# Pixel spectra on two 64-column tiles of TensorE, real parts below and imaginary parts above

## The chip, the cores and the metric

One core of a Trainium2 chip. The metric is device time in microseconds (us) of one launch. Engines: TensorE (PE for matmuls, PEld for weight loads), VectorE (DVE), ScalarE (ACT), GpSimd (POOL) and SyncE (SP), which issues transfers. TensorE writes to PSUM; VectorE and ScalarE copy from there to SBUF. An address in both is a partition (128 of them) and an offset.

## The reference, cut to what matters

```python
x = x + L0(groupnorm(x))      # 3x3 convolution, plus a product with 16x16 kept frequencies
x = x + L1(groupnorm(x))      # convolution by 10x10 transforms, below; x is (16, 64, 128, 128), fp32

# L1, M_TILE = 8, N = 10, PAD = 1
tiles = xp[:, :, 8 rows apart, 8 columns apart, 10 x 10]     # 16 x 16 tiles of each channel
Xre, Xim = t2d(tiles, None, FWD, 1.0)                        # the pixel spectra
Yre = einsum('blixy,oixy->bloxy', Xre, w_re) - einsum('blixy,oixy->bloxy', Xim, w_im)
Yim = einsum('blixy,oixy->bloxy', Xre, w_im) + einsum('blixy,oixy->bloxy', Xim, w_re)
out, _ = t2d(Yre, Yim, INV, 1 / N); out = out[..., 1:9, 1:9]
```

The input is real, so 50 of the 100 frequencies (`SLOTS`) hold all, each with a real and an imaginary part; `PX` = 100 values per tile before and after the transform.

## The kernel before, in words

The 16 images are worked off one after the other, two to a trip of a hardware loop; parts of the next image's first layer run between. An image lies in SBUF as 128 partitions: channels 0 to 63 of the upper half of the picture on the lower partitions, of the lower half on the upper ones (`h` = 0, 1). Order on TensorE per image (`image` of the tensor block): `coefficients` (L903), `convolve` (L919 to L925, with `rows_dft`, L846, of the next image put between its fills), `columns_dft` (L864), then the second layer: `pixels_and_spectra` of tile group 0, `products` (L975) of group 0, `pixels_and_spectra` of group 1, `transpose` (L1001), `products` of group 1 with the first half's inverses (L1022), `transpose`, and the second half's inverses with the next image's filter between (L880, L889).

`pixels_and_spectra` is the stage that changes. A group is 64 tiles of each half picture, in 16 fills of four. In fill n:
- VectorE's `gather` (L556) copies eight tiles at a time into the buffer `tb`;
- TensorE transposes four tiles (L948): 128 partitions (half, channel) x 100 pixels become 100 partitions x 128 in PSUM bank `ps`;
- ScalarE copies that to `px` (L750);
- TensorE multiplies (L961): `px`, 128 columns of it, is the stationary operand, `fwd` with 100 columns (50 real, 50 imaginary) the moving one; out come 128 partitions (half, channel) x 100 in PSUM, four tiles to a bank. One fill goes to each bank of a pair `pw[r]`; transposes of fill n+1 are issued ahead of the spectra of fill n;
- after every second fill the pair `pw[r]` is copied to `spec`, the stationary operand of `products`. `spec` has (real or imaginary, channel) on its partitions and (frequency, half, tile) along the free axis, so real and imaginary parts and the halves change places: the copy goes in pieces of 64 partitions, one for each half and part. VectorE (`spectra`, L575) takes all four pieces of an even pair and the two of the upper half of an odd pair; ScalarE (L763) takes the other two of an odd pair.

TensorE's order is written out by hand, and semaphores carry the counts: `t1_full`, `t1_done` (transposes written, copied), `px_used` (spectra written, one increment per fill), `fw_even`, `fw_odd_upper`, `fw_odd_lower` (pairs copied). VectorE gathers the buffer for the pair after next before it copies the present pair. Between the groups it works off `statistics` (L444) of the next image. `products` of a group waits for all copies of that group; `transpose` does not, but ScalarE's casts for it (L791) stand behind ScalarE's copies. GpSimd's sums for the next image (L391) wait for the group's last transpose.

An fp32 matmul shows as two loads and two matmuls in the profile, a transpose as one of each. `rows_dft` (L846) has a stationary operand of 32 columns and puts its four outputs of a block on four 32-partition strips of one bank; all other matmuls of the kernel use 100 or 128 columns.

Of the kernel before, what the change touches and what calls it, by code (L numbers as in the profile page):

```python
# [8 lines left out]
C, H, W = 64, 128, 128  # L9
P = 128  # L10
# [6 lines left out]
PX = N_FREQ * N_FREQ  # L17
SLOTS = PX // 2
# [9 lines left out]
T1_FILLS = PAIRS // GRP // 4  # L28
FW_FILLS = T1_FILLS // 2
FQ_FILLS = -(-SLOTS // 4)  # L30
# [115 lines left out]
def conv_preact_kernel(nc, x, p_w, q_w, cw0, cw1, w_mix, conv_b, bias, c_ident, c_ident16, c_gmean, c_fwd,  # L146
# [11 lines left out]
    with ctx:  # L158
        def sb(name, shape, dt=f32):
            return ctx.enter_context(nc.sbuf_tensor(name, shape, dt))  # L160

        def sem(name):
            return ctx.enter_context(nc.semaphore(name))
# [8 lines left out]
        spec = s_x[:, 0:SLOTS * P].rearrange("p (f t) -> p f t", t=P)  # L172
# [22 lines left out]
        px = [sb(f"px{r}", [P, 4 * P]) for r in range(2)]  # L195
        ident, ident16 = sb("ident", [P, P]), sb("ident16", [P, P], f16)
        gmean, fwd, inv = sb("gmean", [P, P]), sb("fwd", [P, PX]), sb("inv", [P, 2 * KEPT], f16)
# [11 lines left out]
        pw = [ctx.enter_context(nc.psum_tensor(f"pw{b}", [P, 2, 512], f32)) for b in range(2)]  # L209
# [30 lines left out]
        px_used = sem("px_used")  # L240

        fw_even, fw_odd_upper, fw_odd_lower = sem("fw_even"), sem("fw_odd_upper"), sem("fw_odd_lower")
        fq_full, fq_done = sem("fq_full"), sem("fq_done")
# [4 lines left out]
        T1_ALL, FW_ALL, FQ_ALL = GRP * T1_FILLS, GRP * FW_FILLS, GRP * FQ_FILLS  # L248
# [7 lines left out]
        def upto(it, u, per_image, k=0):  # L256


            return it * (U * per_image) + (u * per_image + k)
# [173 lines left out]
        def _(dve):  # L433
# [27 lines left out]
            def variance(it, u, n):  # L461
                dve.wait_ge(stat_mean, upto(it, u, 4, 2 * n + 2))
                dve.tensor_scalar(sm[n][:, 4:5], ps[0][:, 0:1], EPS, None, ALU.add).then_inc(v_ready, 1)
# [19 lines left out]
            def constant_term(it, u):  # L483

                link(scale(it, u, 0))
                dve.tensor_scalar(dcs[0:C, :], sm[0][0:C, 8:9], float(H * W), None, ALU.mult).then_inc(norm_ready, 1)
# [57 lines left out]
            def gather(it, u, n):  # L544

                th, tw = 8 * n // TILES, 8 * n % TILES
                if n >= 2:

                    dve.wait_ge(t1_full, upto(it, u, T1_ALL, 2 * (n - 1)))
                last = th == HALF // M_TILE - 1  # L550
                dve.wait_ge(xn_ready, upto(it, u, 2, 2 if last else 1))
                need = min(HALF, M_TILE * th + M_TILE + 1)
                band = min(b for b in range(len(BANDS)) if BANDS[b] >= need)
                if band:
                    dve.wait_ge(pool_step, upto(it, u, POOL, BOX_STEPS + band))
                dve.tensor_copy(tb[n % 2].rearrange("p (t y x) -> p t y x", t=8, y=N_FREQ),  # L556
                                windows(M_TILE * th, M_TILE * tw)).then_inc(tb_ready, 1)

            def spectra(it, u, grp, more):


                for n in range(FW_FILLS):
                    k = grp * FW_FILLS + n
                    if more and grp and n == 2:
                        constant_term(it, u + 1)
                    if k + 2 < TB_ALL:
                        gather(it, u, k + 2)
                    dve.wait_ge(px_used, upto(it, u, T1_ALL, 2 * (k + 1)))
                    if n == 0 and grp > 0:
                        dve.wait_ge(fq_full, upto(it, u, FQ_ALL, grp * FQ_FILLS))  # L570
                    for h in ((1,) if n % 2 else (0, 1)):
                        src = pw[n % 2][C * h:C * h + C, :, 0:4 * PX].rearrange("p b (t v f) -> p v f b t", v=2, f=SLOTS)
                        for v in range(2):
                            dst = spec[C * v:C * v + C, :, 64 * h + 8 * n:64 * h + 8 * n + 8].rearrange("p f (b t) -> p f b t", b=2)
                            ins = dve.tensor_copy(dst, src[:, v])  # L575
                    ins.then_inc(fw_odd_upper if n % 2 else fw_even, 1)
                    if more and grp and n == 0:
                        variance(it, u + 1, 0)
# [22 lines left out]
            def image(it, u, more):  # L601
# [3 lines left out]
                gather(it, u, 0)  # L605
                gather(it, u, 1)
                spectra(it, u, 0, more)
                if more:
                    statistics(it, u + 1)
# [59 lines left out]
        def _(act):  # L669
            def root(it, u, n):  # L670
                act.wait_ge(v_ready, upto(it, u, 2, n + 1))
                act.activation(sm[n][:, 5:6], sm[n][:, 4:5], ACT.Sqrt).then_inc(sd_ready, 1)
# [67 lines left out]
            def pixels_and_spectra(it, u, grp, more):  # L740
                for n in range(T1_FILLS + 1):
                    if more and grp and n == 5:
                        root(it, u + 1, 0)
                    if n < T1_FILLS:
                        k = grp * T1_FILLS + n
                        act.wait_ge(t1_full, upto(it, u, T1_ALL, k + 1))
                        if k >= 2:

                            act.wait_ge(px_used, upto(it, u, T1_ALL, k - 1))
                        act.copy(px[n % 2][0:PX, :], ps[2 + n % 2][0:PX, :]).then_inc(t1_done, 1)  # L750

                    if n < 4:
                        continue
                    m = (n // 4) * 2 - 1
                    k = grp * FW_FILLS + m
                    if n % 4 == 0:
                        act.wait_ge(px_used, upto(it, u, T1_ALL, 2 * (k + 1)))
                        if m == 1 and grp > 0:
                            act.wait_ge(fq_full, upto(it, u, FQ_ALL, grp * FQ_FILLS))
                    for v in (range(2) if n == T1_FILLS else range(n % 4, n % 4 + 1) if n % 4 < 2 else ()):  # L760
                        src = pw[1][0:C, :, 0:4 * PX].rearrange("p b (t v f) -> p v f b t", v=2, f=SLOTS)
                        dst = spec[C * v:C * v + C, :, 8 * m:8 * m + 8].rearrange("p f (b t) -> p f b t", b=2)
                        ins = act.copy(dst, src[:, v])  # L763
                        if v == 1:
                            ins.then_inc(fw_odd_lower, 1)

            def products(it, u, grp):
                for n in range(FQ_FILLS):
# [66 lines left out]
        def _(pe):  # L835
            def mean(it, u, n, j):

                pe.wait_ge(stat_ready, upto(it, u, 4, 2 * n + j + 1))
                pe.matmul(ps[1 - j][:, 0:1], gmean[:, :], sm[n][:, 0:1] if j == 0 else sm[n][:, 3:4],
                          start=True, stop=True).then_inc(stat_mean, 1)  # L840
# [95 lines left out]
            def pixels_and_spectra(it, u, grp, more):  # L936

                for n in range(T1_FILLS + 1):
                    if more and grp and n == 2:
                        mean(it, u + 1, 0, 1)  # L940
                    if n < T1_FILLS:
                        k = grp * T1_FILLS + n
                        if k >= 2:
                            pe.wait_ge(t1_done, upto(it, u, T1_ALL, k - 1))
                        pe.wait_ge(tb_ready, upto(it, u, TB_ALL, k // 2 + 1))
                        for j in range(4):
                            tile = tb[(k // 2) % 2][:, PX * (4 * (k % 2) + j):PX * (4 * (k % 2) + j) + PX]
                            ins = pe.transpose(ps[2 + n % 2][0:PX, P * j:P * j + P], tile, ident[:, :])  # L948
                        ins.then_inc(t1_full, 1)
                    if n >= 1:  # L950
                        m = n - 1
                        k = grp * FW_FILLS + m // 2
                        if m % 2 == 0 and k >= 2:

                            for done in ((fw_odd_upper, fw_odd_lower) if k % 2 else (fw_even,)):
                                pe.wait_ge(done, upto(it, u, FW_ALL // 2, k // 2))
                        if m == 0 and grp == 1:
                            pe.wait_ge(fq_done, upto(it, u, FQ_ALL, FQ_FILLS))
                        pe.wait_ge(t1_done, upto(it, u, T1_ALL, grp * T1_FILLS + m + 1))
                        for j in range(4):  # L960
                            ins = pe.matmul(pw[(m // 2) % 2][:, m % 2, PX * j:PX * j + PX],  # L961
                                            px[m % 2][:, P * j:P * j + P], fwd[:, :], start=True, stop=True)
                        ins.then_inc(px_used, 1)

            def products(it, u, grp, inverses=False):
# [154 lines left out]
```

## Time and profile before

| | us |
|---|---|
| median of 3 runs | 3019.52 (3014.94 to 3023.0) |
| the profiled execution | 3014.87 |
| its span, first to last instruction | 3013.1 |
| granted clock of TensorE, mean | 0.931 |

The profile is that of one execution; the span is what its instructions cover, and the rest lies ahead of the first and behind the last. A granted clock of 1.00 is 2.4 GHz and 0.50 is 1.2 GHz.

### The profile page before, as it was taken

The numbers are of one execution on the slowest core, as the hardware profiler recorded it, in microseconds if no ns is written. First come the engines' busy times: TensorE is split into PE (matmuls) and PEld (weight loads), VectorE is DVE, ScalarE is ACT, GpSimd is POOL, SyncE is SP. The second block draws the span as 40 slices with busy tenths as digits, with TensorE's granted clock in tenths as the row PEclk, the third lists the DMA queues.
The fourth block names the chain that finished last, engine by engine and source line by source line (L and its number), as shares of the span: only waits on it lengthen the run. The fifth ranks groups of instructions, "written<-read, shape, count | busy, mean of one in ns | idle before, by whom it ended". The sixth has DMA issues, their size and how long they took to land.

```text
span 3013.1 us, 63593 instructions
## 1 busy us (share of the span) xinstructions
PE 2572.1 (85%) x22592; PEld 2069.3 (69%) x22592; DVE 2160.2 (72%) x3741; ACT 1299.1 (43%) x2177; POOL 1038.0 (34%) x1542
## 2 busy tenths in 40 slices
PE   3498997989988899798988989799897989989887
PEld 1377685876858678485876858668585776858676
DVE  2577776777767767687777777677786777777765
ACT  1145352453626345263452535435263452535434
POOL 4417143171512516134171432616224171432610
PEclk9799998999989989899898999999998899999998
DMA  7040603315051330603315051240603306051202
GB/s 226 23 90 9 161 2 104 67 41 128 5 143 24 82 88 9 162 2 96 74 31 140 2 133 37 65 106 6 164 2 87 83 9 161 2 133 30 57 1 57
DMA packets 145215, 213.94 MB, mean 71 GB/s; under 512 B 6500, under 2 KB 138212, under 8 KB 138468
## 3 DMA queue, kind: packets, MB, share of 16 engines
q1 hardware_dynamic: 137728, 134.24, 18.8%
q0 software_dynamic: 5408, 73.67, 9.9%
q8 instruction: 202, 3.31, 0.5%
q10 hardware_dynamic: 1732, 1.54, 0.2%
q14 instruction: 145, 1.19, 0.1%
HBM read 142.31 MB, written 67.11 MB: 70 GB/s over the span
## 4 chain that ended last, share of the span: by engine, by line
PE 66%; DVE 11%; issue 9%; POOL 8%; DMA 3%; ACT 3%; DVEq 0%; POOLq 0%; ACTq 0%; SPq 0%
PE pw L961 14%; PE pw L975 12%; PE ps L948 7%; PE ps L919 7%; PE ps L920 6%; PE ps L1022 5%; POOL g L377 5%; PE pw L846 3%; DVE u L587 2%; DMA xh<-in_x_dram 2%; DVE s_x L575 2%; PE ps L903 2%; PE pw L889 2%; PE ps L1001 2%; POOL carry L271 2%
## 5 line engine op out<-in xcount | busy, mean ns | idle before, releaser
L271 POOL TENSOR_TENSOR carry<-carry 16x1 f32<-16x1 f32 x624 | 210.7, 338 | 1663.0 <-DVE sm L474 888.5
L961 PE MATMUL pw<-fwd,px 128*128 128x100 f32 x4096 | 549.5, 280 | 12.2 <-DVE s_x L575 7.1
L575 DVE COPY s_x<-pw 64x400 f32<-64x400 f32 x768 | 440.0, 573 | 143.0 <-PE pw L961 134.8
L961 PEld LDWEIGHTS pw<-fwd,px 128*128 128x128 f32 x4096 | 513.7, 197 | 25.1 <-ACT px L750 12.5
L524 DVE TENSOR_TENSOR xr<-ps,xr 64x512 f32<-64x512 f32 x512 | 352.6, 689 | 155.4 <-PE ps L925 150.1
L377 POOL TENSOR_SCALAR g<-xr,sm 64x512 f32<-64x512 f32 (+2 forms) x544 | 437.8, 805 | 22.9
L975 PE MATMUL pw<-wf,s_x 128*128 128x128 f32 x3200 | 409.2, 285 | 29.8 <-DVE s_x L575 29.8
L750 ACT COPY px<-ps 100x512 f32<-100x512 f32 x512 | 298.4, 586 | 280.7 <-PE ps L948 278.0
L975 PEld LDWEIGHTS pw<-wf,s_x 128*128 128x128 f32 x3200 | 383.8, 198 | 32.4 <-ACT s_x L763 28.3
L948 PE MATMUL ps<-ident,s_x 128*100 128x128 f32 x2048 | 322.7, 286 | 52.4 <-DVE s_x L556 52.4
L780 ACT COPY u<-pw 128x512 f32<-128x512 f32 (+1 forms) x416 | 235.5, 570 | 257.2 <-PE pw L975 257.2
L1001 PE MATMUL ps<-ident,u 128*100 128x128 f32 x2048 | 286.0, 279 | 62.5 <-DVE u L587 54.0
L444 DVE BATCH_NORM_STATS2 st<-xr 128x6 f32<-128x512 f32 x512 | 316.4, 678 | 23.1 <-DMA xr<-in_x_dram 22.1
L587 DVE TENSOR_TENSOR u<-ps,u 100x512 f16<-100x512 f32 x512 | 316.8, 682 | 8.2 <-ACT u L791 8.2
L791 ACT CAST u<-ps 100x512 f16<-100x512 f32 x512 | 284.8, 590 | 77.2 <-PE ps L1001 74.7
L1001 PEld LDWEIGHTS ps<-ident,u 128*100 128x100 f32 x2048 | 213.1, 128 | 146.7 <-DVE u L587 120.5
L495 DVE TENSOR_TENSOR s_x<-s_x,g 128x512 f32<-128x512 f32 (+1 forms) x272 | 187.6, 690 | 150.6 <-POOL s_x L391 146.0
L391 POOL TENSOR_TENSOR s_x<-g 128x512 f32<-128x512 f32 x224 | 238.6, 1065 | 150.4 <-PE ps L948 132.4
L948 PEld LDWEIGHTS ps<-ident,s_x 128*100 128x100 f32 x2048 | 247.9, 141 | 56.7 <-DVE s_x L556 46.6
L919 PE MATMUL ps<-s_x,w 128*128 128x512 f32 x512 | 281.2, 631 | 0.2
L920 PE MATMUL ps<-s_x,w 128*128 128x512 f32 x512 | 263.2, 596 | 0.0
L1022 PE MATMUL ps<-inv,u 100*128 100x64 f16 x6144 | 215.7, 194 | 45.9 <-DVE u L587 35.9
(78 smaller groups left out, 2737.0 us busy)
## 6 DMA issues: line engine op xcount, KB each, us to landing
xr<-in_x_dram SPq DMA_DIRECT2D x32, 2048.0 KB, 19.5
out_dram<-xr POOLq DMA_DIRECT2D x64, 1024.0 KB, 12.6
xh<-in_x_dram SPq DMA_DIRECT2D x192, 256.0 KB, 3.5
u<-in_x_dram SPq DMA_DIRECT2D x64, 256.0 KB, 4.0
wf<-in_p_w_dram POOLq DMA_DIRECT2D x1, 3200.0 KB, 12.8
u<-in_q_w_dram POOLq DMA_DIRECT2D x1, 3200.0 KB, 20.0
rows<-in_c_rows_dram ACTq DMA_DIRECT2D x1, 512.0 KB
taps<-in_c_taps_dram ACTq DMA_DIRECT2D x1, 384.0 KB
```

The costliest lines, as they stand in the source:

```text
L377: pool.tensor_scalar(dst, x1[C * h:C * h + C, lr:lr + 2 * cnt - 1:2, :], sm[0][C * h:C * h + C, 6:7], sm[0][C * h:C * h + C, 8:9], ALU.mul ...
L444: return dve.bn_stats(st[:, m, :], x1[:, 4 * m:4 * m + 4, :].rearrange("p r w -> p (r w)"))
L524: ins = dve.tensor_tensor(dst, ps[n % 2][C * par:C * par + C, :].rearrange("p (r w) -> p r w", w=W), dst, ALU.add)
L575: ins = dve.tensor_copy(dst, src[:, v])
L587: dve.tensor_tensor(low, ps[(n + 2) % 4][0:PX, :].rearrange("p (o h t) -> p t h o", o=4, h=2), high, ALU.subtract).then_inc(t2_low, 1)
L919: pe.matmul(bank[:, :], w0[:, :], s[:, r:r + 4, :].rearrange("p r w -> p (r w)"), start=True, stop=False)
L920: pe.matmul(bank[:, :], w1[:, :], s[:, r + 1:r + 5, :].rearrange("p r w -> p (r w)"), start=False, stop=False)
L948: ins = pe.transpose(ps[2 + n % 2][0:PX, P * j:P * j + P], tile, ident[:, :])
L961: ins = pe.matmul(pw[(m // 2) % 2][:, m % 2, PX * j:PX * j + PX], px[m % 2][:, P * j:P * j + P], fwd[:, :], start=True, stop=True)
L975: ins = pe.matmul(wide[n % 4][:, P * j:P * j + P], spec[:, 4 * n + j, :], wf[:, 4 * n + j, :], start=True, stop=True)
L1001: ins = pe.transpose(ps[(n + 2) % 4][0:PX, P * j:P * j + P], yt[:, 4 * n + j, :], ident[:, :])
L1022: ins = pe.matmul(ps[n % 2][:, KEPT * j:KEPT * j + KEPT], qt[v][0:PX, t, :, :].rearrange("p h o -> p (h o)"), inv[0:PX, KEPT * w:KEPT * w ...
```

## The change

A fill's spectra are written by 16 matmuls in place of 4. For each of the four pixel tiles, for each half (`h`) and part (`v`), the 64 columns of `px` that hold this half are the stationary operand and the 50 columns of `fwd` for this part the moving one. The output goes to 64 partitions, the lower for real and the upper for imaginary parts, and to bank h of the pair, so each matmul uses one of two 64-column tiles of TensorE, alternately. PSUM then already has (part, channel) on its partitions, and a pair is copied in whole partitions: an even pair by one copy of VectorE (128 partitions x 800), an odd one by one copy each of VectorE and ScalarE (128 x 400). Waits and counts of the semaphores are as before.

```diff
 # VectorE, spectra
-                    for h in ((1,) if n % 2 else (0, 1)):
-                        src = pw[n % 2][C * h:C * h + C, :, 0:4 * PX].rearrange("p b (t v f) -> p v f b t", v=2, f=SLOTS)
-                        for v in range(2):
-                            dst = spec[C * v:C * v + C, :, 64 * h + 8 * n:64 * h + 8 * n + 8].rearrange("p f (b t) -> p f b t", b=2)
-                            ins = dve.tensor_copy(dst, src[:, v])
+                    h = n % 2
+                    src = pw[n % 2][:, h:2, 0:8 * SLOTS].rearrange("p h (t f) -> p h f t", f=SLOTS)
+                    dst = spec.rearrange("p f (h t) -> p h f t", h=2)[:, h:2, :, 8 * n:8 * n + 8]
+                    ins = dve.tensor_copy(dst, src)
 # ScalarE, pixels_and_spectra
-                    if n < 4:
+                    if n < 4 or n % 4:
                         continue
-                    m = (n // 4) * 2 - 1
+                    m = n // 2 - 1
                     k = grp * FW_FILLS + m
-                    if n % 4 == 0:
-                        act.wait_ge(px_used, upto(it, u, T1_ALL, 2 * (k + 1)))
-                        if m == 1 and grp > 0:
-                            act.wait_ge(fq_full, upto(it, u, FQ_ALL, grp * FQ_FILLS))
-                    for v in (range(2) if n == T1_FILLS else range(n % 4, n % 4 + 1) if n % 4 < 2 else ()):
-                        src = pw[1][0:C, :, 0:4 * PX].rearrange("p b (t v f) -> p v f b t", v=2, f=SLOTS)
-                        dst = spec[C * v:C * v + C, :, 8 * m:8 * m + 8].rearrange("p f (b t) -> p f b t", b=2)
-                        ins = act.copy(dst, src[:, v])
-                        if v == 1:
-                            ins.then_inc(fw_odd_lower, 1)
+                    act.wait_ge(px_used, upto(it, u, T1_ALL, 2 * (k + 1)))
+                    if m == 1 and grp > 0:
+                        act.wait_ge(fq_full, upto(it, u, FQ_ALL, grp * FQ_FILLS))
+                    src = pw[1][:, 0, 0:8 * SLOTS].rearrange("p (t f) -> p f t", f=SLOTS)
+                    act.copy(spec[:, :, 8 * m:8 * m + 8], src).then_inc(fw_odd_lower, 1)
 # TensorE, pixels_and_spectra
                         for j in range(4):
-                            ins = pe.matmul(pw[(m // 2) % 2][:, m % 2, PX * j:PX * j + PX],
-                                            px[m % 2][:, P * j:P * j + P], fwd[:, :], start=True, stop=True)
+                            t = SLOTS * (4 * (m % 2) + j)
+                            for h in range(2):
+                                for v in range(2):
+                                    ins = pe.matmul(pw[(m // 2) % 2][C * v:C * v + C, h, t:t + SLOTS],
+                                                    px[m % 2][:, P * j + C * h:P * j + C * h + C],
+                                                    fwd[:, SLOTS * v:SLOTS * v + SLOTS], start=True, stop=True)
                         ins.then_inc(px_used, 1)
```

## Rows read from the trace of the kernel before

**Rows 1.** The page, part 1: busy time, share of the span, instructions of each engine.
```profile
PE 2572.1 (85%) x22592; PEld 2069.3 (69%) x22592; DVE 2160.2 (72%) x3741; ACT 1299.1 (43%) x2177; POOL 1038.0 (34%) x1542
```

**Rows 2.** The page, part 4: the chain that ended last, by engine and line.
```profile
PE 66%; DVE 11%; issue 9%; POOL 8%; DMA 3%; ACT 3%; DVEq 0%; POOLq 0%; ACTq 0%; SPq 0%
PE pw L961 14%; PE pw L975 12%; PE ps L948 7%; PE ps L919 7%; PE ps L920 6%; PE ps L1022 5%; POOL g L377 5%; PE pw L846 3%; DVE u L587 2%; DMA xh<-in_x_dram 2%; DVE s_x L575 2%; PE ps L903 2%; PE pw L889 2%; PE ps L1001 2%; POOL carry L271 2%
```

**Rows 3.** Windows of image 4: end of first group, its start, second group.
```profile
core 0: us, PE busy (x) PEld busy (x) DVE busy (x) ACT busy (x) POOL busy (x), PEclk, DMA share, GB/s
912.20:931.60 19.40, 19.35 (x176) 19.13 (x174) 15.80 (x28) 11.15 (x21) 1.74 (x1) 1.00 0.08 18
901.90:912.20 10.30, 7.10 (x34) 6.70 (x35) 3.68 (x13) 4.17 (x7) 6.41 (x6) 0.50 0.90 178
...
944.80:967.70 22.90, 22.10 (x199) 21.43 (x198) 17.50 (x38) 12.68 (x25) 3.76 (x7) 1.00 0.01 1
```

**Rows 4.** Groups by line, shapes apart: busy us, mean ns, idle before and releasers.
```profile
L961 PE MATMUL pw<-fwd,px 128*128 128x100 f32 x4096 | 549.5, 280 | 12.2 <-DVE s_x L575 7.1 <-ACT px L750 5.1
...
L575 DVE COPY s_x<-pw 64x400 f32<-64x400 f32 x768 | 440.0, 573 | 143.0 <-PE pw L961 134.8
L975 PE MATMUL pw<-wf,s_x 128*128 128x128 f32 x3200 | 409.2, 285 | 29.8 <-DVE s_x L575 29.8
...
L513 DVE COPY u<-ps 128x1024 f16<-128x1024 f16 x64 | 77.2, 1222 | 70.6 <-issue 49.3 <-PE ps L903 20.3
```

**Rows 5.** Chain of waits: first cold fill, then one in steady state (start, us, what).
```profile
910.29 1.85 PE pw L961 x8
...
927.92 0.44 PE ps L948 x4
928.36 0.87 PE pw L961 x8
```

**Rows 6.** Timeline at the end of the first group: start, us, engine, line.
```profile
929.26 2.33 DVE L575 COPY s_x<-pw 64x400 f32<-64x400 f32 x4 [0.60 <-PE pw L961]
...
929.50 2.05 PE L961 MATMUL pw<-fwd,px 128*128 128x100 f32 x16
...
931.62 0.58 DVE L556 COPY s_x<-u 128x800 f32<-128x800 f32 x1
932.12 1.16 DVE L575 COPY s_x<-pw 64x400 f32<-64x400 f32 x2
...
933.41 0.82 PE L975 MATMUL pw<-wf,s_x 128*128 128x128 f32 x5 [1.86 <-DVE s_x L575]
```

**Rows 7.** Timeline of the second group: a wait inside it, and its end.
```profile
957.74 1.13 PE L961 MATMUL pw<-fwd,px 128*128 128x100 f32 x8 [0.49 <-DVE s_x L575]
...
967.76 0.99 ACT L763 COPY s_x<-pw 64x400 f32<-64x400 f32 x2 [1.22 <-PE pw L961]
...
968.77 3.23 ACT L791 CAST u<-ps 100x512 f16<-100x512 f32 x6
```

**Rows 8.** Timeline of TensorE's matmuls around one block of L846.
```profile
863.02 1.02 PE L920 MATMUL ps<-s_x,w 128*128 128x512 f32 x2
...
865.01 1.02 PE L920 MATMUL ps<-s_x,w 128*128 128x512 f32 x2
...
866.19 0.63 PE L846 MATMUL pw<-xh,dft 128*32 128x512 f32 x3
866.21 0.62 PE L846 MATMUL pw<-u,dft 128*32 128x512 f32 x1
866.64 0.61 PE L846 MATMUL pw<-xh,dft 128*32 128x512 f32 x3
...
868.15 0.59 PE L920 MATMUL ps<-s_x,w 128*128 128x512 f32 x1
```

**Rows 9.** Timeline of the weight loads of the same block.
```profile
866.19 0.12 PEld L846 LDWEIGHTS pw<-xh,dft 128*32 128x32 f32 x3
...
866.22 0.12 PEld L846 LDWEIGHTS pw<-xh,dft 128*32 128x32 f32 x3
```

## The prediction

> **What bounds the kernel now.** I read the page from the top: busy shares, then the chain that ended last, then one image's stages, then the instructions of the stage that changes. TensorE is busy 85% of the span and VectorE 72% [rows 1], and an average says little over stages with different limits. The chain is what to look at: two thirds of it is TensorE, its largest line is L961, the matmul that is rewritten, and L948, the transpose that alternates with it, is third; the copies of L575 hold 2% [rows 2]. So the change puts its hand on the line with most of the chain and takes work from an engine that has little.
>
> The stage itself confirms it. There are two groups in each of 16 images, so 32 passes through this stage, of 16 fills each. At full clock TensorE is busy 19.35 of 19.40 us in the first group and 22.10 of 22.90 in the second, VectorE 15.80 and 17.50 [rows 3]. In steady state a fill is 0.44 us of transposes and 0.87 us of L961, eight instructions for four matmuls since each fp32 matmul runs as two passes [rows 5]: 1.31 us. TensorE gives the pace; the copies have slack, except at three places that I price below.
>
> **The change, part by part.**
>
> *Loads and matmuls.* A fill now has 16 matmuls in place of 4, in two passes 32 loads and 32 streams, half of them on each column tile. The moving side shrinks from 100 to 50 columns and the stationary side from 128 to 64, so the work of one tile is 16 loads and 16 streams, if the two tiles run side by side. That they can is to be seen at L846, the only column tiles of this kernel: its four 32-column tiles start their first passes together and their second passes 0.45 us later [rows 8], where one after the other eight passes would take over 3 us. The loads of the second pass start 0.03 us after those of the first, long before the first matmuls end [rows 9], so in a tile a load hides behind a matmul.
>
> A load of 128 columns sets L961's pace, 0.87 us / 8 = 0.109 us [rows 5]; one of 32 columns takes 0.03 us [rows 9]. Between them 64 columns should take 0.055 us. The stream of 512 columns takes 0.45 less the load's 0.03, some 0.43 us [rows 8], so 50 columns take 0.042 us and the load is the longer. A tile's fill is 16 x 0.055 + 0.04 for the last stream = 0.92 us against 0.87: the halving buys nothing, because every pixel tile is now loaded twice, once for the real and once for the imaginary columns. Bounds: 0.75 us if only the streams count (16 x 0.042 and one load and a margin), 1.76 us if the loads of the two tiles take turns (32 x 0.055). I take 0.92: +0.05.
>
> *Switching between whole array and tiles.* Transposes (whole array) and spectra (tiles) alternate in every fill. What that costs is to be read around L846. Without it, L920 comes again after 865.01 - 863.02 = 1.99 us; with it, after 868.15 - 865.01 = 3.14 us [rows 8]. The block costs 1.15 us, and its two passes stream for 2 x 0.43 = 0.86. The other 0.29 us is going in and out, and the loads that can't be hidden behind the neighbour's matmul. I take 0.29 us for each block here; bounds 0 (the 64-column tile needs no such pause) and 0.36 (a longer load exposed on both sides). The Trainium skill, "TensorEngine Tiling (Array Packing)", section Key Properties, says that changing the tiling mode, not just the tile, drains the engine. By that rule the pause belongs to the change of mode and carries over to 64 columns, which speaks against this change; the trace agrees, with its 0.29 us at L846.
>
> A group has 15 such blocks: 14 fills alone, and the last two together, which have no transposes between them (L961 x16 in rows 6). The double block's second fill adds 0.01 us. So a group grows by 15 x (0.05 + 0.29) = 5.1 us, 32 groups by 163 us. Nothing covers it: TensorE is the pacing engine here.
>
> *The copies.* Even fills: four copies of 64x400 become one of 128x800; odd ones: two on VectorE and two on ScalarE become one each of 128x400. A 64x400 copy takes 0.573 us and one of 1024 elements 1.222 us [rows 4]; the time goes by elements of a partition, so 128x400 stays at 0.57 and 128x800 lies between 0.57 and 1.15, about 1.0. On VectorE that is 128 x 1.0 + 128 x 0.57 = 201 us in place of 440 us, but it counts only where TensorE waits:
> - End of the first group. L961 ends near 931.55; VectorE is still at the four copies of the fill before, then gathers (L556, 0.58), then makes its two copies, and the products start at 933.41 [rows 6]. With one copy of 1.0 the gather is over before L961 ends, one copy of 0.57 follows, and the products start after some 0.7 us in place of 1.86. Gain 1.13 us, times 16 = 18 us. VectorE's statistics, queued behind, start earlier by as much, so nothing new is late.
> - Middle of the second group. L961 waits 0.49 us for L575, which the statistics have delayed [rows 7]. Faster copies and slower matmuls both remove it: 16 x 0.49 = 8 us. L961's whole idle time on L575 is 7.1 us [rows 4], which agrees.
> - End of the second group. ScalarE's last two copies (0.99 us) stand ahead of the first cast L791 [rows 7]. One copy of 0.49 lets it start up to 0.5 us earlier; the transposes it needs come some 0.15 us later for the switch. I take 0.35, times 16 = 5 us.
>
> *Nothing else moves.* Waits and semaphore counts stay as they are, one increment per fill, and no DMA is added. GpSimd's sums wait for the last transposes of the stage, so they move with it. The program of TensorE grows, and its instruction fetch with it; I price that at nothing: it runs under TensorE's own work, and where it fell behind, TensorE would stand without a wait that the profile names.
>
> *Sum.* 163 - 18 - 8 - 5 = +132 us on the profiled execution's 3014.9 us: 3147 us. The median of the runs shown is 4.6 us (0.15%) above that execution, so 3151; I say 3150.
>
> **The rivals.**
>
> *The switch is free (other side).* If a 64-column tile needs no pause, the sum loses 15 x 0.29 x 32 = 139 us and ends at 3010 to 3015: no change. If the loads then run shorter too, so that a fill takes 0.75 in place of 0.92, that is 512 x 0.17 = 87 us more: 2925 us, faster. Against it speaks L846 in rows 8. It decides below 31 / 480 = 0.065 us of total excess per block, where the gains of the copies pay for it. Chance 0.12: 0.09 faster, 0.03 the same.
>
> *The tiles take turns.* If loads of the two tiles come one at a time, a fill takes 1.76 in place of 0.92: 512 x 0.84 = 430 us more, about 3580. Against it: the first loads of a block start together and the second ones 0.03 us later [rows 9]. For it: those were eight loads ahead of long matmuls; here 32 must follow each other without a break. Chance 0.07.
>
> *Load and stream don't overlap within a tile.* Then each pass is load plus stream, 0.055 + 0.042 us, a fill 16 x 0.097 = 1.55 us, 512 x 0.63 = 323 us over the forecast, about 3470. Against it: L846's second loads start 0.4 us before its first matmuls make way [rows 8, 9]. Chance 0.03. The Trainium skill, "TensorE: Matmul & The Clock Gate", Part 3, section The mechanism, says that a load overlaps running matmuls only when its row group differs, and all rows are used here, so by that rule this rival would hold; L846 in the trace does not agree.
>
> *The clock.* In front of the first group the granted clock is 0.50 for some 10 us and a fill's L961 takes 1.85 us there [rows 3, 5], against 0.87 at full clock; it rises while this stage's first fills run. With pauses in every fill it may rise later. Ten fills more at half clock per image cost 16 x 10 x 1.64 = 260 us, 3410; two fills more, 50 us, 3200. In the steady stage of before it stays at 1.00. Chance 0.08.
>
> **How the numbers follow.** Forecast 0.70, free switch 0.12, turns 0.07, no overlap 0.03, clock 0.08. The forecast's own range: 0.75 for the matmuls gives 512 x -0.12 + 139 - 31 = +47 us (3065); 1.0 us and a switch of 0.36 give 512 x 0.13 + 173 - 20 = +220 us (3240). I give 3060 to 3240: it leaves out the turns and the missing overlap (0.10), the faster half of the free switch (0.07) and the worse part of the clock (0.03). A measurement of this kernel tells 0.3%, 9 us, from no change. Faster 0.10, same 0.04, slower 0.86.
>
> **What would show it.** In the changed profile a fill should take about 1.65 us in steady state in place of 1.31, with gaps near 0.1 us on either side of a block of 32 matmuls on L961's successor, and two of these in flight at a time. The block's first to last matmul tells loads (0.055 apart on a tile) from turns (0.11 or more). VectorE's copies should fall to 128 of about 1.0 and 128 of 0.57 us, its busy time by some 240 us, and the idle time ahead of the products from 29.8 us in all to about 12. The granted clock in the stage should stay at 1.00. I am wrong if the gaps are missing (then no slower than before), or if fills take over 2 us.

## The result, and the profile after

| | us |
|---|---|
| before, median of 4 runs | 3020.78 (3014.94 to 3023.0) |
| after, median of 4 runs | 3119.47 (3113.95 to 3134.24) |
| ratio after / before | 1.0337, 95% interval 1.0296 to 1.0379 |
| profiled execution after (span, granted clock) | 3134.24 (3132.5, 0.932) |

The change makes the kernel 99 us slower. The profiled execution of after is the slowest of the four, 119.4 us above that of before; 15 us of these stand in a stage that the change doesn't touch, as is shown below.

Part 1 of the page of after (columns as in [rows 1]), and part 4, the chain that ended last, by engine and line ([rows 2]):

```profile
PE 2723.9 (87%) x34880; PEld 2116.4 (68%) x34880; DVE 1926.5 (61%) x3229; ACT 1238.7 (40%) x2049; POOL 1033.7 (33%) x1542
```
```profile
PE 70%; POOL 9%; DVE 8%; issue 7%; DMA 3%; ACT 2%; POOLq 0%; DVEq 0%; ACTq 0%; SPq 0%
PE pw L958 17%; PE pw L973 11%; PE ps L942 10%; PE ps L913 7%; PE ps L914 6%; POOL g L377 5%; PE ps L1020 5%; PE pw L840 3%; DVE u L586 2%; DMA xh<-in_x_dram 2%; POOL carry L271 2%; PE pw L883 2%; PE pw L858 2%; POOL s_x L391 2%; PE ps L897 2%
```

The lines moved up a little: L958 is the new spectra matmul (before L961), L942 the transposes (L948), L973 the products (L975), L574 VectorE's copies (L575), L759 ScalarE's (L763). VectorE has 234 us less to do, and the copies no longer stand among the chain's lines. The chain has more TensorE in it: 27% for spectra and transposes, where it was 21%.

The chain of waits around the first group of image 4 (start us, us, what; [rows 5] and [rows 6] answer to it): the first block, a fill in steady state, the end.

```profile
937.01 1.89 PE pw L958 x32
...
958.82 0.57 PE ps L942 x4
959.39 1.07 PE pw L958 x32
...
961.04 2.03 PE pw L958 x64
...
963.09 0.58 DVE s_x L574
...
963.79 4.28 PE pw L973 x36
```

The first block still runs at half clock. In steady state a fill takes 0.57 + 1.07 = 1.64 us in place of 0.44 + 0.87 = 1.31. The block itself is shorter than 1.07 us, as a view below shows; the chain counts the way in and out of the tiles with the instructions on both sides. Behind the last block one copy of 0.58 stands before the products, where two copies and a gather stood [rows 6].

Windows of the same image (columns as in [rows 3]): first fills, rest of the first group, second group.

```profile
935.10:945.30 10.20, 10.20 (x178) 8.82 (x180) 3.60 (x6) 4.01 (x7) 5.48 (x3) 0.80 0.43 73
945.30:963.00 17.70, 17.70 (x406) 15.24 (x402) 6.83 (x11) 6.85 (x12) 0.00 (x0) 1.00 0.02 4
975.20:1001.70 26.50, 26.18 (x581) 22.62 (x579) 11.03 (x23) 11.32 (x22) 3.72 (x7) 1.00 0.02 3
```

The granted clock rises in the first fills and is 1.00 from there on. TensorE is busy without a gap, and VectorE is down to 39% of the stretch, so nothing but TensorE sets the pace.

The timeline of TensorE for one such block (start, us, engine, line; in brackets idle time before):

```profile
951.10 1.01 PEld L958 LDWEIGHTS pw<-fwd,px 128*64 128x64 f32 x32 [0.18 <-issue]
...
951.10 1.14 PE L958 MATMUL pw<-fwd,px 128*64 128x50 f32 x32
```

The 32 loads of a block start within 0.88 us: 16 per tile, which follow each other every 0.058 us. The last matmul starts 0.92 us after the first load, and the two tiles' matmuls start 6 ns apart. The weight-load path stands idle for 0.18 us ahead of each block, with no wait named ("issue").

Groups by line (busy us, mean ns, then idle time before and its releasers; [rows 4]):

```profile
L958 PE MATMUL pw<-fwd,px 128*64 128x50 f32 x16384 | 593.8, 228 | 7.0 <-ACT px L749 7.0
L973 PE MATMUL pw<-wf,s_x 128*128 128x128 f32 x3200 | 395.3, 279 | 12.0 <-DVE s_x L574 12.0
L1020 PE MATMUL ps<-inv,u 100*128 100x64 f16 x6144 | 225.4, 198 | 45.7 <-DVE u L586 36.0 <-DVE xr L598 9.6
L574 DVE COPY s_x<-pw 128x800 f32<-128x800 f32 x128 | 126.9, 992 | 275.3 <-PE pw L958 275.3
L574 DVE COPY s_x<-pw 128x400 f32<-128x400 f32 x128 | 73.6, 575 | 204.6 <-PE pw L958 204.6
L759 ACT COPY s_x<-pw 128x400 f32<-128x400 f32 x128 | 63.1, 493 | 85.5 <-PE pw L958 85.5
```

The products' matmul has come down from 285 to 279 ns [rows 4] without being touched. This table has the stages of both traces, from the start of the first matmul to the start of the last (the last two rows begin with the last matmul of the stage ahead), added up over the 16 images:

| stage | before | after | difference |
|---|---|---|---|
| spectra of the first group | 371.4 | 449.3 | +77.9 |
| from there to the products | 34.2 | 15.5 | -18.7 |
| products of the first group | 192.2 | 178.4 | -13.9 |
| spectra of the second group | 360.6 | 425.1 | +64.6 |
| transposes behind it | 174.2 | 167.4 | -6.8 |
| inverses of the second half (L1020) | 245.3 | 260.7 | +15.4 |

All others are within 1.2 us. The products ran at full clock in all 16 images, 11.15 us each; before, nine images had a mean clock near 0.87 there. Windows of before (columns as in [rows 3]) over the first group's products of two images, one of each kind:

```profile
383.93:395.09 11.16, 11.16 (x100) 11.16 (x101) 10.14 (x18) 6.59 (x12) 0.00 (x0) 1.00 0.00 1
570.75:583.55 12.80, 12.72 (x99) 12.72 (x100) 10.22 (x18) 6.52 (x12) 0.00 (x0) 0.87 0.01 1
```

The inverses went the other way, at a lower clock. Whether that belongs to this execution or to the change is open. For the execution speaks that one of the experiments with whole-array matmuls shows such a plus too (+12.7), that the two that make one half of this change show none (-3 and -2), and that the other three executions of after were 10 to 20 us shorter, at a mean granted clock of 0.936 to 0.940. Against it: the four runs below that are built on after all show a plus there, of 5 to 18 us.

### The profile page after: what moved, and what is told of

It reads as the page before. It is cut to its first block, busy times and chain, and to the rows that moved or that the text cites. A ratio compares the mean times of both kernels' runs of the same rounds, so it can differ in the third digit from the quotient of the medians.

```text
span 3132.5 us, 87529 instructions
## 1 busy us (share of the span) xinstructions
PE 2723.9 (87%) x34880; PEld 2116.4 (68%) x34880; DVE 1926.5 (61%) x3229; ACT 1238.7 (40%) x2049; POOL 1033.7 (33%) x1542
## 4 chain that ended last, share of the span: by engine, by line
PE 70%; POOL 9%; DVE 8%; issue 7%; DMA 3%; ACT 2%; POOLq 0%; DVEq 0%; ACTq 0%; SPq 0%
PE pw L958 17%; PE pw L973 11%; PE ps L942 10%; PE ps L913 7%; PE ps L914 6%; POOL g L377 5%; PE ps L1020 5%; PE pw L840 3%; DVE u L586 2%; DMA xh<-in_x_dram 2%; POOL carry L271 2%; PE pw L883 2%; PE pw L858 2%; POOL s_x L391 2%; PE ps L897 2%
## 5 line engine op out<-in xcount | busy, mean ns | idle before, releaser
L958 PE MATMUL pw<-fwd,px 128*64 128x50 f32 x16384 | 593.8, 228 | 7.0 <-ACT px L749 7.0
L958 PEld LDWEIGHTS pw<-fwd,px 128*64 128x64 f32 x16384 | 532.6, 141 | 99.0 <-issue 83.5
L574 DVE COPY s_x<-pw 128x800 f32<-128x800 f32 (+1 forms) x256 | 200.5, 783 | 479.9 <-PE pw L958 479.9
L973 PE MATMUL pw<-wf,s_x 128*128 128x128 f32 x3200 | 395.3, 279 | 12.0 <-DVE s_x L574 12.0
L942 PE MATMUL ps<-ident,s_x 128*100 128x128 f32 x2048 | 340.8, 295 | 52.4 <-DVE s_x L556 52.4
L973 PEld LDWEIGHTS pw<-wf,s_x 128*128 128x128 f32 x3200 | 370.0, 192 | 13.9 <-ACT s_x L759 12.3
L942 PEld LDWEIGHTS ps<-ident,s_x 128*100 128x100 f32 x2048 | 219.4, 135 | 79.8 <-DVE s_x L556 46.5
L1020 PE MATMUL ps<-inv,u 100*128 100x64 f16 x6144 | 225.4, 198 | 45.7 <-DVE u L586 36.0
## 6 DMA issues: line engine op xcount, KB each, us to landing
out_dram<-xr POOLq DMA_DIRECT2D x64, 1024.0 KB, 12.7
wf<-in_p_w_dram POOLq DMA_DIRECT2D x1, 3200.0 KB, 12.8
```

Source lines behind the costliest of these rows:

```text
L958: ins = pe.matmul(pw[(m // 2) % 2][C * v:C * v + C, h, t:t + SLOTS], px[m % 2][:, P * j + C * h:P * j + C * h + C], fwd[:, SLOTS * v:SLOTS ...
L973: ins = pe.matmul(wide[n % 4][:, P * j:P * j + P], spec[:, 4 * n + j, :], wf[:, 4 * n + j, :], start=True, stop=True)
L1020: ins = pe.matmul(ps[n % 2][:, KEPT * j:KEPT * j + KEPT], qt[v][0:PX, t, :, :].rearrange("p h o -> p (h o)"), inv[0:PX, KEPT * w:KEPT * w ...
```

## The experiments

**The two halves alone: copies, matmuls.** The theory puts the loss into the matmuls and a gain of some 30 to 50 us into the copies. The first run keeps the whole-array matmuls and takes the new copies, which then move the wrong parts to the wrong places; the second does the reverse. The output of neither is the reference's, but the work is the same. The edit of the first is the diff's VectorE and ScalarE parts without this one, that of the second this one alone:

```diff
-                            ins = pe.matmul(pw[(m // 2) % 2][:, m % 2, PX * j:PX * j + PX],
-                                            px[m % 2][:, P * j:P * j + P], fwd[:, :], start=True, stop=True)
+                            for h in range(2):
+                                for v in range(2):
+                                    ins = pe.matmul(pw[(m // 2) % 2][C * v:C * v + C, h, t:t + SLOTS],
...
```

> Whole-array matmuls as before, copies of the changed kernel alone (128 partitions x 800 and x 400). The copies take the values without moving parts and halves to their partitions, so the products work on spectra in the wrong places; every instruction's size is that of the changed kernel. My theory (the copies gain at the ends of the groups, the matmuls lose): the gap ahead of the products falls from 2.1 to 1.0 us, the products run at full clock in every image, the wait in the second group goes: 19 + 14 + 7 + 8 = 48 us below before, about 2973 us. Rival (the copies are off the path, and the changed kernel's whole difference is that of TensorE's instructions): same as before, 3020 us.

Measured 2959.52 us, ratio 0.9796 (0.9771 to 0.9821): 61.7 us faster. Its chain at the end of the first group:

```profile
911.32 1.90 PE pw L955 x16
...
913.25 0.59 DVE s_x L574
...
913.96 2.05 PE pw L969 x16
```

One copy stands between spectra and products, and by stages the gap is 18.0 us shorter, the second group 11.3 (its wait inside [rows 7]), the products 13.9 through a full clock, the transposes 4.2. These four terms come to 47 us, where 48 was expected. The 14 us by which the run beats the expectation lie elsewhere: 8 in small pieces of the other stages of its profiled execution, and 6 because the median of before that it is held against, 3021.18, is above the profiled 3014.87.

> Matmuls on two 64-column tiles as in the changed kernel, copies of before in their old pieces, which take the values from the old places, so the products work on spectra in the wrong places. My theory: a fill takes 1.64 us in place of 1.31 as in the changed kernel, 15 blocks per group with 0.34 us each and nothing given back by the copies: 480 x 0.34 = 163 us, less the 8 us of the wait in the second group that slower matmuls hide: 3020 + 155 = about 3175 us. Rival (copies are off the path): 3119 us, as the changed kernel.

Measured 3129.57 us, ratio 1.0367 (1.0342 to 1.0393). The spectra grow by 73.0 and 62.6 us, which is the loss. But the run stays 45 us below its expectation: 19 us of that lie in the spectra, which were expected to grow by 155, 5 in a shorter gap and 14 in the products, which again show the mean of a full clock, though with the old copies:

```profile
L979 PE MATMUL pw<-wf,s_x 128*128 128x128 f32 x3200 | 395.3, 279 | 25.8 <-DVE s_x L575 25.8
...
L964 PE MATMUL pw<-fwd,px 128*64 128x50 f32 x16384 | 591.0, 227 | 5.1 <-ACT px L750 5.1
```

L964 has no wait for L575 left: the slower matmuls alone remove the second group's wait. So two gains, that wait (11 us) and the products' clock (14 us), come with either half, and the halves don't add: +108 and -62 make +47, and together they gave +99. 25 of these 52 us are the two gains that were counted twice. In the profiled executions 5 us more lie in the first group's spectra, 4 in the gap and 20 in the inverses; the rest is small pieces, and none of these is explained. Beside tile matmuls the new copies are worth only 10 us by the medians, and the two kernels' times overlap.

**Fewer changes of shape.** If the loss is in the way in and out of the tiles, two fills' transposes and then two fills' spectra should need about half as many changes, 7 in a group in place of 15.

```diff
-                for n in range(T1_FILLS + 1):
+                order = [('t', n) for n in range(4)]
+                for i in range(FW_FILLS):
+                    order += [('s', 2 * i), ('s', 2 * i + 1)]
+                    order += [('t', n) for n in (2 * i + 4, 2 * i + 5) if n < T1_FILLS]
```

> The changed kernel with the order of TensorE's fills altered: transposes of two fills, then spectra of two fills, so 7 blocks of spectra in a group in place of 15, the same matmuls, copies and buffers; ScalarE's copy of an odd pair stands one px copy later. My theory (0.29 us for each change between whole array and tiles and back): 8 x 32 = 256 changes fewer, 74 us, about 3045 us. Rival (the loss is in the four times as many matmuls and the doubled loads, 142 us over 16384 matmuls): no change, 3119 us.

Measured 3124.42 us, ratio 1.0338 (1.0309 to 1.0368): the rival's number. The chain says why, and it isn't that changes are free:

```profile
959.78 2.03 PE pw L962 x64
...
961.83 0.60 ACT px L749
...
962.54 0.64 PE ps L946 x4
963.18 2.03 PE pw L962 x64
```

The block of two fills takes 2.03 us. Behind it the second transposes wait for ScalarE's copy out of their PSUM bank, which waits for the last spectra to let go of `px`: two fills take 3.40 us against 3.29. A new wait has eaten the gain. The next run gives the transposes a third bank:

```diff
-                            ins = pe.transpose(ps[2 + n % 2][0:PX, P * j:P * j + P], tile, ident[:, :])
+                            ins = pe.transpose(ps[(2, 3, 1)[n % 3]][0:PX, P * j:P * j + P], tile, ident[:, :])
```

> The paired order of the run before it, 7 blocks of spectra in a group in place of 15, with a third PSUM bank for the transposes, so that a fill's transposes no longer wait for the px copy that waits for the last spectra. Matmuls and copies as in the changed kernel. My theory (the pairs saved 256 changes of 0.27 us, and the new wait for the px copy took them back): two fills take 3.0 us in place of 3.29 and 3.41, about 3119 - 256 x 0.28 = 3048 us. Rival (fewer changes save nothing, the loss is in the number of matmuls and loads): 3120 us again.

Measured 3058.47 us against 3016.02, ratio 1.0138 (1.0121 to 1.0155). The chain of it:

```profile
933.15 1.01 PE ps L946 x8
934.16 2.00 PE pw L962 x64
936.16 1.01 PE ps L946 x8
```

Two fills take 3.01 us in place of 3.29: one change less is worth 0.27 us. By the trace the spectra of the two groups are 71 us shorter than in after, 0.28 for each of the 256 changes that are gone. The matmuls are as many as before, so it isn't their number that this loss goes by.

**More changes of shape.** The opposite test: half of the next transposes go into the middle of each block.

```diff
                         for j in range(4):
...
+                            if j == 2 and n < T1_FILLS:
+                                transposes(range(2, 4)).then_inc(t1_full, 1)
```

> The changed kernel with each block of spectra split in two by the second half of the next fill's transposes: 30 blocks in a group in place of 15, the same matmuls, copies and buffers. My theory: 480 more changes at 0.29 us and 0.04 us for one more last stream that nothing hides: 480 x 0.33 = 158 us, about 3277 us. Rival (loss in number of matmuls and loads): no change, 3119 us.

Measured 3593.56 us, ratio 1.1905 (1.1875 to 1.1935), far over the 3277 expected. Chain in the second group, then windows of a first and of a second group:

```profile
1130.09 0.60 PE pw L965 x16
1130.70 0.35 PE ps L943 x2
1131.05 0.60 PE pw L965 x16
```
```profile
1060.00:1100.00 40.00, 40.00 (x448) 29.07 (x448) 8.16 (x12) 9.10 (x16) 0.00 (x0) 0.50 0.01 2
1120.00:1150.00 30.00, 29.57 (x566) 22.51 (x568) 10.38 (x20) 10.55 (x20) 3.46 (x6) 1.00 0.01 2
```

In the second group a half fill takes 0.96 us, a fill 1.92 against 1.64: one change more costs 0.27 us, where 0.33 was expected. In the first group the clock stayed at 0.50 in all 16 images until at least its last 0.6 us, though TensorE had no idle time in the window above; the spectra took 822 us where after has 449. The prediction's clock rival is thus real, one step further on than this change goes. The last run of this pair keeps the first five fills as they are in after and splits only the later ones:

```diff
-                        if n == 0:
+                        if n < 5:
...
-                            if j == 2 and n < T1_FILLS:
+                            if j == 2 and 5 <= n < T1_FILLS:
```

> The changed kernel with blocks of spectra split in two as in the run with 30 blocks, but only from the sixth fill of each group on: 11 more changes in a group. My theory (the pauses keep a low clock low but do not lower a high one): the clock rises in the first fills as in the changed kernel and stays at 1.00; 352 changes at 0.27 us, 95 us, about 3215 us. Rival (so many pauses lower the clock by themselves): the first groups fall back to 0.50, some 11 of 16 fills at twice the time, over 3400 us.

Measured 3224.69 us against 3020.3, ratio 1.068 (1.0651 to 1.0709). Windows of its first fills, the rest of its first group, and the second group:

```profile
957.30:967.30 10.00, 10.00 (x170) 8.38 (x170) 3.10 (x5) 3.42 (x6) 5.45 (x3) 0.81 0.47 75
967.30:988.20 20.90, 20.75 (x409) 15.89 (x408) 7.59 (x11) 7.33 (x13) 0.00 (x0) 1.00 0.01 3
1000.60:1030.60 30.00, 29.46 (x581) 23.10 (x579) 10.73 (x23) 11.30 (x22) 3.60 (x7) 1.00 0.01 2
```

Once the clock is up, the same split fills leave it at 1.00, in all 16 images. 11 fills in each of 32 groups have a change more; at 0.27 us that is 96 us, and the run is 105 us over after (0.30 a change).

**Tiles without the second load.** Tiles by half picture: the same 64 columns of `px`, but all 100 columns of `fwd` against them, so that each pixel tile is loaded once. Layout and copies are those of before.

```diff
-                            ins = pe.matmul(pw[(m // 2) % 2][:, m % 2, PX * j:PX * j + PX],
-                                            px[m % 2][:, P * j:P * j + P], fwd[:, :], start=True, stop=True)
+                            for h in range(2):
+                                ins = pe.matmul(pw[(m // 2) % 2][C * h:C * h + C, m % 2, PX * j:PX * j + PX],
+                                                px[m % 2][:, P * j + C * h:P * j + C * h + C], fwd[:, :],
+                                                start=True, stop=True)
```

> The kernel before with each spectra matmul split by half picture: 64 columns of px to each of two column tiles, all 100 columns of fwd as the moving side, the layout in PSUM and the copies as before. 15 blocks in a group as in the changed kernel, but half its matmuls, no doubled load. My theory: a tile's block is 8 streams of 0.086 and one open load, 0.745 us in place of 0.92, so a fill takes 1.644 - 0.175 = 1.47 us, 448 fills at 0.163 more than before, 73 us, less the products' clock (14 us) and the wait in the second group (8 us): about 3071 us. Rival (loss goes by number of matmuls and loads): a fill of 1.31 or less, 3010 us or faster.

Measured 3037.07 us against 3016.02, ratio 1.0071 (1.0054 to 1.0088); 3071 was expected. Its chain, and the timeline of one block (weight loads, matmuls):

```profile
918.36 0.84 PE pw L962 x16
919.19 0.57 PE ps L948 x4
919.77 0.84 PE pw L962 x16
```
```profile
919.70 0.71 PEld L962 LDWEIGHTS pw<-fwd,px 128*64 128x64 f32 x16 [0.18 <-issue]
...
919.70 0.91 PE L962 MATMUL pw<-fwd,px 128*64 128x100 f32 x16
```

A fill takes 1.41 us, where 1.47 was expected. On a tile a load and a stream of 100 columns follow each other every 0.086 us, and the last matmul starts 0.66 us after the first load, where after has 0.92 and whole-array matmuls 0.87: tiles do make the matmuls shorter when nothing is loaded twice. But of the fill 1.41 - 0.44 - 0.66 = 0.31 us are left for the change of shape, more than the 0.21 gained. The products' full clock, priced at 14 us, did not come: 8 of 16 images.

**The copies' gain without tiles.** Whole-array matmuls as before. ScalarE takes the lower half of every pair, not only of the odd ones, and the gather at the end of the first group goes behind the last copies.

```diff
-                    for h in ((1,) if n % 2 else (0, 1)):
+                    for h in (1,):
...
-                            ins.then_inc(fw_odd_lower, 1)
+                            ins.then_inc(fw_odd_lower if m % 2 else fw_even_lower, 1)
```

> The kernel before with whole-array matmuls; ScalarE takes the lower half's two pieces of the even pairs too, and VectorE gathers for the second group behind its last copies of the first. My theory (what the copies gain lies at the ends of the groups, in the wait of the second group and in the products' clock, and needs no column tiles): gap ahead of the products from 2.1 to 1.5 us, 9 us; products at full clock, 14 us; the wait in the second group gone, 8 to 11 us: about 2988 us. Rival (only the merged copies of whole partitions gain): 3020 us.

Measured 2985.02 us against 3016.02, ratio 0.989 (0.987 to 0.9909), within 3 us of what was expected. By stages: gap to the products -8.2, products -12.2 (full clock in 15 of 16 images), second group -13.3, and in this profiled execution +12.7 at the inverses.

**Put together.** Tiles by half picture, in pairs, with the third bank; first with nearly the old division of the copies (ScalarE's share one fill later), then with that of the run above.

> Tiles by half picture as in the run above, in the paired order with the third PSUM bank: 7 blocks in a group, half the changed kernel's matmuls, copies as before but ScalarE's one fill later. My theory: two fills take 0.87 for transposes, 0.055 + 16 x 0.086 for spectra and 0.29 for the change, 2.59 us, as before (2.61); with the products at full clock about 3000 us. Rival (VectorE's copies, 4.65 us for four fills against TensorE's 5.2, become the bound): over 3020 us.

Measured 3051.93 us against 3016.02, ratio 1.012 (1.0099 to 1.0142); 3000 was expected. Its chain, and the first row of TensorE's waits (what it waited for, us in all, times, longest):

```profile
931.10 0.57 DVE s_x L575
...
931.68 0.58 DVE s_x L575
...
932.27 0.58 DVE s_x L575
...
932.88 0.59 DVE s_x L556
...
933.51 1.08 PE ps L952 x8
```
```profile
PE ps L952 <- DVE s_x L556: 113.3, 127, 4.5
```

The transposes wait for a gather that stands behind a row of VectorE's copies: 113.3 us, where before has 52.4. The rival held, and VectorE had become late.

> Column tiles by half picture, paired order, third PSUM bank, and the copies split evenly: VectorE takes the two pieces of the upper half of every pair, ScalarE the two of the lower half; the gather for the second group stands behind the last copies of the first. My theory (the paired halves lost to VectorE, which stood between TensorE's transposes and its own copies): two fills take 2.53 us in place of 2.61, 256 x 0.08 = 20 us less than the balanced kernel with whole-array matmuls, about 2965 us. Rival (ScalarE, with 2 x 0.59 and 2 x 0.49 us in 2.5, becomes the bound in VectorE's place): 2985 us or more.

Measured 2954.46 us against 3020.3, ratio 0.9787 (0.976 to 0.9815): faster than both kernels of this case. Its chain and the same row of waits:

```profile
899.78 1.52 PE pw L970 x32
901.30 1.01 PE ps L956 x8
902.32 1.52 PE pw L970 x32
```
```profile
PE ps L956 <- DVE s_x L557: 67.1, 30, 4.5
```

Two fills take 2.53 us against 2.61 of before, and the waits for the gather are down to 67 us.

## Why the prediction was right, and where it was off

The sign, the mechanism and the range held: 3150 was forecast, within 3060 to 3240, and 3119 was measured. The sum was +132 us; by medians it is +99. Step by step:

- *Loads and matmuls, +0.05 us a fill.* Held. A block's last matmul starts 0.92 us after its first load, a tile's passes 0.058 us apart (0.055 was estimated). The halving bought nothing because the loads set the pace and there are twice as many: with streams of 100 columns the passes of the run by half picture are 0.086 us apart, so 50 columns alone would need about 0.043 (an estimate).
- *Switching, +0.29 us a block.* Held in size: 1.644 - 0.44 - 0.92 = 0.28 us, and the runs with more and with fewer changes gave 0.27 a change each. (The last stream's 0.04 us is in these; the prediction had it in the block.) The rule in the Trainium skill, "TensorEngine Tiling (Array Packing)", Key Properties, that a change of the tiling mode drains the engine, agrees with these.
- *15 such blocks in a group, +163 us.* Over-sized. 14 fills cost 0.337 us more each, and the last double block only 0.14 (2.03 against 1.89 in the chain of before), since its way out falls into the wait for the copies or into the next stage: 4.86 us, 155 for 32 groups. Measured are 77.9 + 64.6, plus the 11.3 us of wait that the second group lost: 153.8.
- *Gap ahead of the products, -18 us.* Held: -18.7; the idle time on copies fell from 29.8 to 12.0 us.
- *Wait in the second group, -8 us.* Under-sized: -11.3 in the run with the copies alone. The row had it: beside the 0.49 us of idle time the eight matmuls behind it took 1.13 us in place of 0.87 [rows 7], so 0.75 us in all.
- *End of the second group, -5 us.* Held: -6.8, and -4.2 with the copies alone.
- *Nothing else moves.* This is the step that failed. The products' stage, which no edit touches, became 13.9 us shorter, because its granted clock was full in all images. The prediction asked whether the clock would come up later in the spectra and didn't look at the clock of the stage behind them. The term was there to be seen in the trace of before: the products took 11.15 us in seven images and 12.6 to 12.8 in nine.

With these sizes the sum is 155 - 18.7 - 11.3 - 13.9 - 6.8 = +104 us, against +99 by medians; the profiled execution's further 15 us are the inverses, which the prediction had at nothing too.

The rivals: the free switch is excluded by the 0.27 us a change, with both signs. Tiles taking turns would show 1.76 us a block, and missing overlap 1.55; it is 0.92. The Trainium skill, "TensorE: Matmul & The Clock Gate", Part 3, The mechanism, has loads overlap running matmuls only where the row group differs; the block of 32 passes on all rows, 0.058 us apart on a tile with a load and a stream of 50 columns in each, doesn't agree. The clock did not stay low here, but did in the run with twice the changes. TensorE's instruction fetch, which the prediction priced at nothing, could also leave idle time without a named wait, as the 0.18 us ahead of each block are; but a block with half the matmuls has 0.18 us too, and with two fills to a block the cost goes with the blocks, not with the instructions.

Not shown is why the products ran at full clock after either half of the change. The likelier cause is TensorE's idle time ahead of them, which both halves shorten: on average 1.86 us an image before, 1.61 with the matmuls alone, 0.75 in after. In before the clock falls to 0.50 in nine images, from 0.4 us ahead of the products' first matmul to 0.6 behind it, so right after that idle time. Over all runs it fits: in the three with 1.86 to 2.01 us there (before, and the two with tiles by half picture and copies much as before) the products ran at full clock in 25 of 48 images, in the eight with 0.74 to 1.61 us in 127 of 128. (The run with twice the changes from the first fill is left out; its clock was still low from the spectra.) No run changes the idle time alone.

## What to carry to other kernels

Count the changes between whole-array and tiled work before splitting a matmul into tiles: here each way in and out cost 0.27 us, nearly a third of the block it stood around, and it is paid once per change, so blocks of one shape are to be put together where the buffers allow it. Halving both sides of a matmul bought nothing here, because the stationary side was then loaded twice; split so that each column is loaded once. And of each rearrangement ask what the next engine in the ring will wait for: two of these runs lost their gain to a buffer or a copy that had become late, and won it back with one bank or another division of the copies.

## What was not expected of the hardware

- The clock depends on where it comes from. With the same split fills it stayed at 0.50 for nearly a whole group of some 50 us when they began at 0.50, and at 1.00 when they began there, each in 16 of 16 images.
- Two 64-column tiles take an fp32 load and a stream of 50 columns each every 0.058 us, side by side, 6 ns apart.
- The stage behind the changed one gained 14 us by its clock alone, with either half of the change. Before, the clock fell at the start of it in nine of 16 images, behind 1.86 us without work for TensorE; in after, behind 0.75 us, in none.
